# The router of an expert layer run in two parts, with a second PSUM bank for turning back

## The chip, the cores and the metric

One NeuronCore of one Trainium2 chip runs the whole program in one launch. The metric is the device time in microseconds (us). Engines are named PE (TensorE), ACT (ScalarE), DVE (VectorE), POOL (GpSimd) and SP (SyncE, which issues the DMAs).

## The reference

Input x is (4, 64, 56, 56). A 7x7 neighbourhood convolution with computed weights is added to it; then come, over tokens of 64 channels (4 images of 3136 tokens), an attention with gates and a mixture of 8 experts, of which each token takes 2:

```python
x = x + conv(group_norm(x))
t = to_tokens(x)
t = t + attn(layer_norm(t))        # r * x + f * z with gates z, r, f
t = t + ffn(layer_norm(t))

def ffn(xf):
    top_w, top_i = lax.top_k(xf @ Wg + bg, 2)
    top_w = softmax(top_w)
    w_dense = sum(one_hot(top_i, 8) * top_w[..., None], axis=1)
    for e in range(8):
        h = gelu(xf @ W1[e] + b1[e])          # 64 -> 256
        out = out + w_dense[:, e:e+1] * (h @ W2[e] + b2[e])
```

## The kernel before

Three stages follow each other: the convolution, the attention, and `gates_and_experts`, which the change touches. Two images share the 128 partitions (a pair, t = 0 or 1). A pair's 3136 tokens are 25 tiles of 128 (the last has 64) in 7 groups of 4 (`NT`, `NG`, `GROUP`), and for the matmuls 7 chunks of 448 (`NCH`, `CH`).

The order of the work is written by hand: each engine has its own program, and semaphores are the only ties. The **front** is a loop of 14 turns, i = 0 to 13 (`FRONT`), for pair 0. Turn i does, where the index exists:

- the gates of chunk i (PE L1712 and L1726, ACT tanh L1906, DVE `residual_of_gates` L2006 to L2009);
- group i - 3: turn tokens to rows (PE `turn` L1743), copy and squares (ACT L1916, L1921), variance (DVE L2019, L2021), its root (POOL L2185), and a turn later the normalising step (DVE L2027);
- group i - 6: turn back (PE `turn_back`, transposes L1757), copy and half-precision cast (ACT L1927, L1929), and a turn later on DVE `lower` (L2034), which subtracts the cast from the bank to get the low half;
- group i - 7: the router's logits (PE `logits`, L1765), 16 columns per tile.

All groups of pair 0 are turned back through one bank, `ps[:, 4]`, so the transposes of group g wait for `lower` of group g - 1 (semaphore `split`). `ps[:, 5]` takes the logits. When groups 0 to 3 are lowered, SP stacks their halves with four DMAs; the first hidden matmuls wait for these (`stacked`).

Behind the loop DVE runs the router over all 50 rows (25 tiles, 2 images) of 8 logits: `biased` (L2043, two pieces), `largest` (L2052), `ranked` (L2057 to L2059), `first_expert` (L2062, L2063), `largest` and `ranked` again, `second_expert` (L2067, L2068). Each but the last of these waits for the one before (`link`). ACT makes the share with one tanh (`share`, L1934), and DVE the weights (`weights`, L2073 to L2077), which raise `w_done`.

Then come 28 **units**, a chunk of one image each, in four parts (`ep`) of four hidden tiles. For each part PE does eight hidden matmuls (L1849, two per tile), then the weights of the previous part, spread over the partitions (L1839), and the previous part's eight output matmuls (L1826); ACT does the GELUs (L1984), DVE copies the spread weights (L2159) and multiplies (L2166), POOL adds the parts (L2229). Other work is put between by a function `aside` on each engine. In units 0 and 1 that is, for pair 0, the turning of the weights, one group in a part: PE `turn_weights` (transposes L1775 into bank `side` = `ps[:, 3]`), ACT a half-precision copy (`weights_half`, L1939), DVE the correction (`weights_out`, L2083, raises `w_out`). The bank is one, so group g's transposes wait for `weights_out` of group g - 1:

```python
def turn_weights(t, g):
    pe.wait_ge(w_done, t + 1)
    if g >= 1:
        pe.wait_ge(w_out, t * NG + g)
```

`turn_weights` stands between a part's hidden matmuls and the spreading. On DVE, what `aside(u, ep)` does stands behind the multiplication of that part. DVE also does the gates of two chunks of pair 1 there: chunk 0 ahead of unit 0, chunk 1 behind its part 0.

Of the kernel before, what the change touches and what calls it, by code (L numbers as in the profile page):

```python
# [14 lines left out]
ALU = mybir.AluOpType  # L15
# [1453 lines left out]
def gates_and_experts(nc, tok, ffn_c, wa, xhat, xT, attn, tres, in_t, t1_dram, rden_dram, total, out):  # L1469
# [8 lines left out]
    with ExitStack() as ctx:  # L1478
# [15 lines left out]
        FRONT = NG + BACK_D + 1  # L1494
        ffn = sb("ffn", [128, FFN_N])
# [71 lines left out]
        def back_bank(t, g):  # L1567

            return ps[:, 4] if t == 0 else side

        def logit_bank(t):

            return ps[:, 5] if t == 0 else side
# [45 lines left out]

        W_TURNS = [((SECOND_AT + 5 + (g + 2) // 4, 2 * ((g + 2) % 4)), g) for g in range(NG)]  # L1620
# [13 lines left out]
        def rows_of(g):  # L1634
            return slice(2 * GROUP * g, min(R, 2 * GROUP * (g + 1)))

# [26 lines left out]
        with nc.Block() as block:  # L1663
# [37 lines left out]
            def _(pe):  # L1701
# [59 lines left out]
                def logits(t, g):  # L1761
                    pe.wait_ge(back_out, t * NG + g + 1 if t == 0 else 2 * NG)
                    for n in group_tiles(g):
                        w = tile_tokens(n)
                        ins = pe.matmul(logit_bank(t)[0:w, 16 * n:16 * n + 16], xhat[:, t, n * TT:n * TT + w],  # L1765
# [3 lines left out]
                def turn_weights(t, g):  # L1769
                    pe.wait_ge(w_done, t + 1)  # L1770
# [125 lines left out]
            def _(act):  # L1896
# [58 lines left out]
                share(0)  # L1955
                act.wait_ge(wt_zero, 2)

                def aside(u, j):
# [4 lines left out]
                    if u < 2 and p % 2 == 0 and 4 * u + p // 2 < NG:  # L1963
                        weights_half(0, 4 * u + p // 2)
# [6 lines left out]
                    if (u, p) == (SECOND_AT + 5, 2):  # L1971
                        share(1)
# [19 lines left out]
            def _(v):  # L1992
# [44 lines left out]
                def biased(t):  # L2037

                    v.wait_ge(logits_done, (t + 1) * NG)
                    for a, w in ((0, NT - 1), (NT - 1, NT)):  # L2040
                        p = TT if a == 0 else LAST
                        bg = mat("bg", 0, 2 * E)[0:p].unsqueeze(1).broadcast_to([p, w - a, 2 * E])
                        ins = v.tensor_tensor(lg[0:p, 2 * a:2 * w, :].rearrange("p (n i) e -> p n (i e)", i=2),  # L2043
                                              logit_bank(t)[0:p, 16 * a:16 * w].rearrange("p (n c) -> p n c", c=16),
                                              bg, ALU.add)
                    link(ins)

                def wide_best(i):
                    return best[:, i, :].unsqueeze(2).broadcast_to([128, R, E])

                def largest(i):
                    link(v.tensor_reduce(best[:, i, :], lg[:, :, :], AX.X, ALU.max))  # L2052
# [348 lines left out]
```

## Time and profile before

| | us |
|---|---|
| median of 3 runs | 1922.78 (1921.21 to 1923.12) |
| profiled execution | 1925.18 |
| its span, first to last instruction | 1923.4 |
| PE busy | 1703.0 (89%) |
| DVE busy | 1200.9 (62%) |
| ACT busy | 1175.9 (61%) |
| POOL busy | 701.8 (36%) |
| `gates_and_experts` begins at | 1391.5 |
| first matmul of unit 0 at | 1442.8 |

Busy shares are means over stages with different limits. Times in a timeline are us from the span's start; "idle before" in square brackets is the time in which the engine had nothing to do, with what ended it. A row can merge neighbouring instructions (x4); its time is from the first start to the last end. PEclk is the clock granted to TensorE as a share of 2.4 GHz.

### The profile page before, as it was taken

Reading aid. Unit: us, or ns where it says so; the run is one execution under the profiler, and the core shown is the slowest. Engines: PE = TensorE matmul, PEld = TensorE weight load, DVE = VectorE, ACT = ScalarE, POOL = GpSimd, SP = SyncE. Lnnn points to the kernel's source line nnn. Section 1 sums busy time; section 2 is a strip of 40 time slices with the busy share of each in tenths; the row PEclk is TensorE's granted clock in tenths of the full one; section 3 lists DMA queues with packets and bytes.
Section 4 is the critical chain, followed back from the end, with each engine's and each line's share of the span. In section 5 each row is a group of like instructions: output and inputs, shape, how many; then the busy total and the mean of one; then the engine's idle time right before and its main releaser. Section 6 shows DMA issues by size and latency. Waiting matters only on the chain. (4 is left out here: it accounts for less than half of the span.)

```text
span 1923.4 us, 34033 instructions
## 1 busy us (share of the span) xinstructions
PE 1703.0 (89%) x13237; PEld 643.3 (33%) x13237; DVE 1200.9 (62%) x1814; ACT 1175.9 (61%) x1605; POOL 701.8 (36%) x401
## 2 busy tenths in 40 slices
PE   6468778778766789999999999999998999999998
PEld 3011111111112544444443444344353334433333
DVE  3239999999987676666656656666275445553343
ACT  3889999999943445444544545444465456565664
POOL 0888988988848310000000000000131114422222
PEclk9899999999988899999999999999998999999999
DMA  2221201201212310000000000100030000010000
GB/s 101 84 103 47 85 34 52 85 35 52 85 33 103 120 34 16 16 16 16 16 16 11 15 16 14 49 16 16 16 108 14 5 8 6 8 42 8 10 8 10
DMA packets 27713, 73.35 MB, mean 38 GB/s; under 512 B 6968, under 2 KB 16184, under 8 KB 26160
## 3 DMA queue, kind: packets, MB, share of 16 engines
q1 hardware_dynamic: 27424, 70.38, 11.3%
q8 instruction: 101, 1.65, 0.4%
q10 hardware_dynamic: 144, 0.96, 0.1%
q14 instruction: 44, 0.36, 0.1%
HBM read 47.91 MB, written 13.62 MB: 32 GB/s over the span
## 5 line engine op out<-in xcount | busy, mean ns | idle before, releaser
L1441 DVE TENSOR_REDUCE at_mpart<-at_ps_m 128x1 f32<-128x384 f32 (+3 forms) x800 | 396.1, 556 | 165.1 <-PE at_ps_m L1119 164.6
L1274 ACT ACTIVATE at_prob<-at_ps_s 128x896 f32<-128x896 f32 x336 | 305.0, 917 | 315.4 <-PE at_ps_s L1137 307.2
L424 POOL TENSOR_TENSOR cm_diff<-front 128x1792 f32<-128x1792 f32 x98 | 320.4, 3273 | 65.0 <-PE cm_ps_hid L608 33.1
L489 DVE TENSOR_TENSOR cm_prod<-cm_ps_ev,win 128x1792 f32<-128x1792 f32 x168 | 333.5, 2018 | 14.5 <-PE cm_ps_acc L654 6.1
L1984 ACT ACTIVATE ge_hid<-ge_ps,ffn 128x448 f32<-128x448 f32 x448 | 249.3, 633 | 123.0 <-PE ge_ps L1849 122.9
L1158 PE MATMUL at_ps_a<-at_prob,win 128*64 128x448 f32 x1344 | 290.0, 552 | 0.0
L1137 PE MATMUL at_ps_s<-vh,front 64*128 64x448 f16 x1344 | 250.6, 350 | 13.1 <-ACT at_prob L1274 7.8
L654 PE MATMUL cm_ps_acc<-cm_prod,cst 128*32 128x504 f32 x1456 | 201.7, 628 | 63.3 <-DVE cm_prod L489 28.2
L1137 PE MATMUL at_ps_s<-vl,front 64*128 64x448 f16 x1344 | 249.9, 349 | 0.0
L1050 POOL TENSOR_TENSOR attn<-attn 64x448 f32<-64x448 f32 x27 | 30.4, 1126 | 482.6 <-DMA attn<-attn 482.6
L1826 PE MATMUL ge_ps<-ge_hid,ffn 128*64 128x448 f32 x896 | 194.6, 555 | 0.5 <-DVE ge_part L2166 0.4
L529 ACT ACTIVATE cm_hid<-cm_ps_hid,cst 128x1792 f32<-128x1792 f32 x98 | 171.0, 1745 | 0.0
L1119 PE MATMUL at_ps_m<-front,vh 64*128 64x384 f16 (+3 forms) x800 | 156.4, 334 | 9.6 <-DVE at_mpart L1441 8.7
L1849 PE MATMUL ge_ps<-attn,w1h 128*128 128x448 f16 (+1 forms) x448 | 160.8, 359 | 0.0
L1849 PE MATMUL ge_ps<-attn,w1l 128*128 128x448 f16 (+1 forms) x448 | 159.7, 357 | 0.0
L2159 DVE COPY ge_wide<-ge_ps 128x448 f32<-128x448 f32 x112 | 69.9, 624 | 134.6 <-PE ge_ps L1839 134.2
L522 ACT ACTIVATE cm_diff<-cm_diff 128x1792 f32<-128x1792 f32 x98 | 147.9, 1509 | 7.7 <-POOL cm_diff L424 7.7
L608 PE MATMUL cm_ps_hid<-cm_diff,cst 32*32 32x448 f32 x2744 | 105.4, 569 | 49.3 <-ACT cm_hid L529 37.6
L431 POOL TENSOR_TENSOR cm_lg<-cm_lg,cm_topb 128x448 f32<-128x448 f32 x98 | 115.4, 1183 | 48.8 <-DVE cm_topb L477 48.8
L2166 DVE SCALAR_TENSOR_TENSOR ge_part<-ge_ps,ffn,ge_wide 128x448 f32<-128x448 f32 x112 | 76.4, 682 | 77.7 <-PE ge_ps L1826 76.1
L1158 PEld LDWEIGHTS at_ps_a<-at_prob,win 128*64 128x64 f32 x1344 | 81.7, 136 | 121.8 <-issue 94.3
L2229 POOL TENSOR_TENSOR cout<-ge_part 128x448 f32<-128x448 f32 x28 | 32.1, 1145 | 246.2 <-DVE ge_part L2166 246.2
(251 smaller groups left out, 2004.0 us busy)
## 6 DMA issues: line engine op xcount, KB each, us to landing
win<-x_dram SPq DMA_DIRECT2D x28, 868.0 KB
at_rden<-rden_dram SPq DMA_DIRECT2D x27, 224.0 KB, 3.3
x_dram<-win SPq DMA_DIRECT2D x4, 962.0 KB
conv_out<-cout SPq DMA_DIRECT2D x28, 112.0 KB, 3.8
win<-x SPq DMA_DIRECT2D x2, 1568.0 KB, 12.2
t_dram<-front SPq DMA_DIRECT2D x2, 1568.0 KB, 6.8
attn<-attn SPq DMA_DIRECT2D x28, 112.0 KB, 2.3
front<-t_dram SPq DMA_DIRECT2D x2, 1568.0 KB, 9.8
```

The source lines that it names most:

```text
L424: pool.tensor_tensor(diff[:, s % ND, 0:n, :].rearrange("p n (r c) -> p n r c", c=W), a.rearrange("p n (r c) -> p n r c", c=W), b, ALU.subt ...
L489: v.tensor_tensor(halves_of(s)[:, hs, :, 0:CH].rearrange("p s (r c) -> p s r c", c=W), ev.rearrange("p s (r c) -> p s r c", c=W), window_o ...
L529: act.activation(hid[0:n, s % 2, :, :], ps_hid[0:n, :, 0:CH], ACT.Relu, bias=vec("t2")[0:n]).then_inc(hrelu_done, 1)
L654: ins = pe.matmul(ps_acc[32 * r:32 * r + 32, hs, 0:CH + EXT], mat("tap_in", 32), halves_of(s)[:, hs, r, :], start=(k == 0), stop=(k == STE ...
L1119: pe.matmul(ps_m[0:w, j % RB, 0:n], queries, xs[rows, b, kb * KEYS:kb * KEYS + n], start=True, stop=True, tile_position=(64 * half, 0)).th ...
L1137: ins = pe.matmul(bank[:, a, :], xs[rows, m, at:at + TT], half[rows, m, columns_of(k)], start=(part + h == 0), stop=(part + h == 2), tile_ ...
L1158: ins = pe.matmul(ps_a[64 * a:64 * a + 64, at], xT[:, m // 2, key, 64 * i:64 * i + 64], moving, start=(s == 0), stop=(s == SL - 1), tile_p ...
L1274: act.activation(prob_of(s)[0:w, 0:a, :], ps_s[0:w, (s + 1 - par) % 2, 0:a, 0:CH], ACT.Exp).then_inc(exp_done, 1)
L1441: v.tensor_reduce(mpart[0:w, a, part:part + 1], ps_m[0:w, j % RB, 0:rough_columns(e)], AX.X, ALU.max).then_inc(rough_max, 1)
L1826: ins = pe.matmul(out_bank(b, k, ep)[64 * a:64 * a + 64, 0:CH], mat("w2", n, C), hid[:, j % NHB, :], start=(h == 0), stop=(h == 1), tile_p ...
L1849: ins = pe.matmul(hidden_bank(j)[:, 0:CH], w[:, n * 128:(n + 1) * 128], own16[b // 2][:, b % 2, columns_of(k)], start=(h == 0), stop=(h == 1))
L1984: act.activation(hid[:, j % NHB, :], hidden_bank(j)[:, 0:CH], ACT.Gelu, bias=mat("b1", n, 1)).then_inc(gelu_done, 1)
```

## The change

The router of pair 0 is run in two parts. Rows 0 to 31 (groups 0 to 3, 16 tiles) are the early part: bias and first maximum in turn 11 of the front, the ranking and first expert in turn 12, the rest behind the loop. Rows 32 to 49 (9 tiles) are the late part: bias behind the loop, the rest in `aside` of unit 0, behind parts 1, 2 and 3; ACT takes the late share behind the second GELU of unit 1. `w_done` counts 1 for the early weights, 2 for the late ones and 3 for those of pair 1, which is otherwise as before. Groups 3 and 5 are turned back through bank 3 (`side`), the others through bank 4, and the transposes of groups 3 to 6 wait for one `lower` less. The logits of groups 4 to 6 go to bank 2. The turning of the weights of groups 4 to 6 comes one part later in unit 1.

```diff
+        EARLY_GROUPS, SIDE_BACK = 4, (3, 5)
+        EARLY_TILES = EARLY_GROUPS * GROUP
...
         def back_bank(t, g):
-            return ps[:, 4] if t == 0 else side
-
-        def logit_bank(t):
-
-            return ps[:, 5] if t == 0 else side
+            if t == 0:
+                return side if g in SIDE_BACK else ps[:, 4]
+            return side
+
+        def logit_bank(t, g=0):
+
+            if t == 0:
+                return ps[:, 5] if g < EARLY_GROUPS else ps[:, 2]
+            return side
         ffn_in = sem("ge_ffn_in")
...
+        FIRST_W_TURNS = [((0, 2 * g) if g < EARLY_GROUPS else (1, 2 * (g - EARLY_GROUPS) + 2), g) for g in range(NG)]
         W_TURNS = [((SECOND_AT + 5 + (g + 2) // 4, 2 * ((g + 2) % 4)), g) for g in range(NG)]
...
+        ALL_ROWS = slice(0, R)
+        EARLY_ROWS, LATE_ROWS = slice(0, 2 * EARLY_TILES), slice(2 * EARLY_TILES, R)
...
                 def turn_back(t, g):
                     pe.wait_ge(normed, t * NG + g + 1)
-                    if g >= 1 and t == 0:
+                    if t == 0 and g >= min(SIDE_BACK):
+                        if g == min(SIDE_BACK):
+                            pe.wait_ge(tanh_done, 3 * PLAIN)
+                        pe.wait_ge(split, g - 1)
+                    elif g >= 1 and t == 0:
                         pe.wait_ge(split, g)
                     elif g >= 1:
...
                 def turn_weights(t, g):
-                    pe.wait_ge(w_done, t + 1)
+                    pe.wait_ge(w_done, 3 if t else 1 if g < EARLY_GROUPS else 2)
                     if g >= 1:
                         pe.wait_ge(w_out, t * NG + g)
...
                 def aside(u, p):
-                    if u < 2 and p % 2 == 0 and 4 * u + p // 2 < NG:
-                        turn_weights(0, 4 * u + p // 2)
+                    for at, g in FIRST_W_TURNS:
+                        if (u, p) == at:
+                            turn_weights(0, g)
...
-                def share(t):
-                    act.wait_ge(diff_done, t + 1)
-                    act.activation(best[:, 2, :], best[:, 1, :], ACT.Tanh, scale=0.5).then_inc(share_done, 1)
+                def share(n, rows):
+                    act.wait_ge(diff_done, n)
+                    act.activation(best[:, 2, rows], best[:, 1, rows], ACT.Tanh, scale=0.5).then_inc(share_done, 1)
...
-                share(0)
+                share(1, EARLY_ROWS)
...
                     if (u, p) == (SECOND_AT + 5, 2):
-                        share(1)
+                        share(3, ALL_ROWS)
+                    if (u, p) == (1, 0):
+                        share(2, LATE_ROWS)
...
-                def biased(t):
-                    v.wait_ge(logits_done, (t + 1) * NG)
-                    for a, w in ((0, NT - 1), (NT - 1, NT)):
-                        p = TT if a == 0 else LAST
+                def biased(t, groups):
+                    v.wait_ge(logits_done, t * NG + groups[-1] + 1)
+                    tiles = range(GROUP * groups[0], group_tiles(groups[-1])[-1] + 1)
+                    cuts = [(tiles[0], tiles[-1] + 1)]
+                    if tiles[-1] == NT - 1:
+                        cuts = [(tiles[0], NT - 1), (NT - 1, NT)]
+                    for a, w in cuts:
+                        p = tile_tokens(a)
                         bg = mat("bg", 0, 2 * E)[0:p].unsqueeze(1).broadcast_to([p, w - a, 2 * E])
                         ins = v.tensor_tensor(lg[0:p, 2 * a:2 * w, :].rearrange("p (n i) e -> p n (i e)", i=2),
-                                              logit_bank(t)[0:p, 16 * a:16 * w].rearrange("p (n c) -> p n c", c=16),
-                                              bg, ALU.add)
+                                              logit_bank(t, groups[-1])[0:p, 16 * a:16 * w]
+                                              .rearrange("p (n c) -> p n c", c=16), bg, ALU.add)
                     link(ins)
-                def wide_best(i):
-                    return best[:, i, :].unsqueeze(2).broadcast_to([128, R, E])
...
+                def largest(i, rows):
+                    link(v.tensor_reduce(best[:, i, rows], lg[:, rows, :], AX.X, ALU.max))
...
+                    if i == BACK_D + 1 + EARLY_GROUPS:
+                        v.wait_ge(divided, 1)
+                        biased(0, range(EARLY_GROUPS))
+                        largest(0, EARLY_ROWS)
+                    if i == BACK_D + 2 + EARLY_GROUPS:
+                        ranked(0, EARLY_ROWS)
+                        first_expert(EARLY_ROWS)
+                biased(0, range(EARLY_GROUPS, NG))
+                largest(1, EARLY_ROWS)
+                ranked(1, EARLY_ROWS)
+                second_expert(EARLY_ROWS)
+                weights(1, EARLY_ROWS)
                 v.wait_ge(wt_zero, 2)
                 residual_of_gates(1, 0)
                 weights_out(0, 0)
...
-                    if 1 <= EP * u + ep + 1 < NG:
-                        weights_out(0, EP * u + ep + 1)
+                    if (u, ep) == (0, 1):
+                        largest(0, LATE_ROWS)
+                        ranked(0, LATE_ROWS)
+                    if (u, ep) == (0, 2):
+                        first_expert(LATE_ROWS)
+                        largest(1, LATE_ROWS)
+                        ranked(1, LATE_ROWS)
+                        second_expert(LATE_ROWS)
+                    if (u, ep) == (0, 3):
+                        weights(2, LATE_ROWS)
+                    for at, g in FIRST_W_TURNS:
+                        if (u, ep) == (at[0], at[1] // 2 - 1):
+                            weights_out(0, g)
```

`ranked`, `first_expert`, `second_expert` and `weights` take rows in the same way as `largest`. The line numbers of the changed file are higher: L2034 is L2052 there, L2043 is L2065, L2052 to L2059 are L2074 to L2081, L2062 and L2063 are L2084 and L2085, L2067 and L2068 are L2089 and L2090, L2073 to L2077 are L2096 to L2100, L2083 is L2106, L2159 is L2196 and L2166 is L2203.

DVE at the end of the front's loop, before: from `lower` of group 3 (`attn<-ge_ps,attn`) to the router's second operation.

```order
L2034 TENSOR_TENSOR attn<-ge_ps,attn 128x512
L2027 TENSOR_TENSOR win<-win,ge_rstd 64x128
L2034 TENSOR_TENSOR attn<-ge_ps,attn 128x512 x2
L2034 TENSOR_TENSOR attn<-ge_ps,attn 128x64
L2043 TENSOR_TENSOR ge_lg<-ge_ps,ffn 128x384
L2043 TENSOR_TENSOR ge_lg<-ge_ps,ffn 64x16
L2052 TENSOR_REDUCE ge_best<-ge_lg 128x50
L2057 TENSOR_TENSOR ge_eq<-ge_lg,ge_best 128x400
```

The same place now, to `first_expert` of the early part:

```order
L2052 TENSOR_TENSOR attn<-ge_ps,attn 128x512
L2045 TENSOR_TENSOR win<-win,ge_rstd 64x128
L2052 TENSOR_TENSOR attn<-ge_ps,attn 128x512
L2065 TENSOR_TENSOR ge_lg<-ge_ps,ffn 128x256
L2074 TENSOR_REDUCE ge_best<-ge_lg 128x32
L2052 TENSOR_TENSOR attn<-ge_ps,attn 128x512
L2079 TENSOR_TENSOR ge_eq<-ge_lg,ge_best 128x256
L2080 TENSOR_TENSOR ge_eq<-ge_eq,ffn 128x256
L2081 TENSOR_REDUCE ge_best<-ge_eq 128x32
L2084 TENSOR_TENSOR ge_one<-ge_eq,ge_best 128x256
L2085 SCALAR_TENSOR_TENSOR ge_lg<-ge_one,ge_lg 128x256
```

Seven operations on 32 rows have come between `lower` of group 4, that of group 5 and that of group 6.

DVE in unit 0, from the product of part 1 to the product of part 3, before:

```order
L2166 SCALAR_TENSOR_TENSOR ge_part<-ge_ps,ffn,ge_wide 128x448
L2083 TENSOR_TENSOR wt<-ge_ps,wt 16x512
L2159 COPY ge_wide<-ge_ps 128x448
L2166 SCALAR_TENSOR_TENSOR ge_part<-ge_ps,ffn,ge_wide 128x448
L2083 TENSOR_TENSOR wt<-ge_ps,wt 16x512
L2159 COPY ge_wide<-ge_ps 128x448
L2166 SCALAR_TENSOR_TENSOR ge_part<-ge_ps,ffn,ge_wide 128x448
```

Now, from the product of part 1 (`ge_part`) to the first operation behind that of part 2:

```order
L2203 SCALAR_TENSOR_TENSOR ge_part<-ge_ps,ffn,ge_wide 128x448
L2074 TENSOR_REDUCE ge_best<-ge_lg 128x18
L2079 TENSOR_TENSOR ge_eq<-ge_lg,ge_best 128x144
L2080 TENSOR_TENSOR ge_eq<-ge_eq,ffn 128x144
L2081 TENSOR_REDUCE ge_best<-ge_eq 128x18
L2106 TENSOR_TENSOR wt<-ge_ps,wt 16x512
L2196 COPY ge_wide<-ge_ps 128x448
L2203 SCALAR_TENSOR_TENSOR ge_part<-ge_ps,ffn,ge_wide 128x448
L2084 TENSOR_TENSOR ge_one<-ge_eq,ge_best 128x144
```

and further on, from the last part of the ranking behind part 2 to the copy for unit 1:

```order
L2089 TENSOR_TENSOR ge_eq<-ge_eq,ge_best 128x144
L2090 TENSOR_TENSOR ge_best<-ge_best 128x18
L2106 TENSOR_TENSOR wt<-ge_ps,wt 16x512
L2196 COPY ge_wide<-ge_ps 128x448
L2203 SCALAR_TENSOR_TENSOR ge_part<-ge_ps,ffn,ge_wide 128x448
L2096 TENSOR_SCALAR ge_best<-ge_best 128x18
L2097 TENSOR_SCALAR ge_best<-ge_best 128x18
L2098 TENSOR_TENSOR ge_one<-ge_one,ge_best 128x144
L2099 TENSOR_TENSOR ge_eq<-ge_eq,ge_best 128x144
L2100 TENSOR_TENSOR ge_lg<-ge_one,ge_eq 128x144
L2196 COPY ge_wide<-ge_ps 128x448
```

Four operations on 18 rows stand ahead of the correction `wt` behind part 1, eight behind part 2, and behind part 3 the five of the late weights in place of a correction.

## Rows read from the trace of the kernel before

**Rows 1.** The page: the span, and PE's busy tenths in 40 slices.
```profile
span 1923.4 us, 34033 instructions
...
PE   6468778778766789999999999999998999999998
```

**Rows 2.** Busy time by stretch: us, then busy us of each engine, clock, DMA share.
```profile
core 0: us, PE busy (x) PEld busy (x) DVE busy (x) ACT busy (x) POOL busy (x), PEclk, DMA share, GB/s
...
1440.00:1441.00 1.00, 0.65 (x3) 0.56 (x4) 0.20 (x1) 0.28 (x2) 0.00 (x0) 0.50 0.01 0
...
1446.00:1452.80 6.80, 0.00 (x0) 0.00 (x0) 6.15 (x14) 2.25 (x4) 0.00 (x0) 0.75 0.00 0
1452.80:1457.00 4.20, 4.16 (x15) 1.89 (x16) 2.99 (x5) 3.09 (x6) 0.00 (x0) 0.52 0.00 0
...
1463.60:1467.10 3.50, 3.50 (x11) 0.78 (x9) 0.62 (x1) 1.62 (x3) 0.00 (x0) 0.51 0.00 0
1467.10:1480.00 12.90, 12.90 (x67) 5.01 (x65) 6.56 (x10) 8.33 (x15) 3.40 (x3) 1.00 0.00 1
```

**Rows 3.** Timeline of PE, end of the front: start us, us, engine, line, instruction.
```profile
1429.41 0.43 PE L1743 MATMUL ge_ps<-tok,front 128*64 128x128 f32 x2
1431.61 0.63 PE L1757 MATMUL ge_ps<-tok,win 128*128 128x128 f32 x4 [1.76 <-DVE attn L2034]
...
1434.21 1.09 PE L1757 MATMUL ge_ps<-tok,win 128*128 128x128 f32 x4 [1.18 <-DVE attn L2034]
```

**Rows 4.** Timeline of ACT, end of the front and beginning of unit 0.
```profile
1432.27 0.58 ACT L1927 COPY win<-ge_ps 128x512 f32<-128x512 f32 x1 [1.65 <-PE ge_ps L1757]
1432.75 0.59 ACT L1929 CAST attn<-ge_ps 128x512 f16<-128x512 f32 x1
1435.34 0.58 ACT L1927 COPY win<-ge_ps 128x512 f32<-128x512 f32 x1 [1.99 <-PE ge_ps L1757]
...
1450.79 1.28 ACT L1984 ACT_TABLE_LOAD   x1
```

**Rows 5.** Timeline of DVE, end of the front and router.
```profile
1430.78 0.68 DVE L2034 TENSOR_TENSOR attn<-ge_ps,attn 128x512 f16<-128x512 f32 x1
...
1432.39 0.69 DVE L2027 TENSOR_TENSOR win<-win,ge_rstd 128x512 f32<-128x512 f32 x1 [0.55 <-POOL ge_rstd L2185]
...
1442.94 0.63 DVE L2043 TENSOR_TENSOR ge_lg<-ge_ps,ffn 128x384 f32<-128x384 f32 x2 [1.63 <-PE ge_ps L1765]
1443.60 0.57 DVE L2052 TENSOR_REDUCE ge_best<-ge_lg 128x50 f32<-128x400 f32 x1
...
1450.28 0.21 DVE L2068 TENSOR_TENSOR ge_best<-ge_best 128x50 f32<-128x50 f32 x1
...
1452.21 0.57 DVE L2077 TENSOR_TENSOR ge_lg<-ge_one,ge_eq 128x400 f32<-128x400 f32 x1
```

**Rows 6.** Timeline of PE in units 0 and 1.
```profile
1452.85 1.02 PE L1775 MATMUL ge_ps<-tok,ge_lg 128*16 128x128 f32 x4 [6.92 <-DVE ge_lg L2077]
...
1463.18 0.60 PE L1775 MATMUL ge_ps<-tok,ge_lg 128*16 128x128 f32 x4 [2.36 <-DVE wt L2083]
...
1464.04 3.23 PE L1826 MATMUL ge_ps<-ge_hid,ffn 128*64 128x448 f32 x8
...
1468.54 0.35 PE L1849 MATMUL ge_ps<-attn,w1l 128*128 128x448 f16 x1
1468.86 0.60 PE L1775 MATMUL ge_ps<-tok,ge_lg 128*16 128x128 f32 x4
...
1476.92 0.60 PE L1775 MATMUL ge_ps<-tok,ge_lg 128*16 128x128 f32 x4
```

**Rows 7.** The chain that ended last, in order of time, unit 0.
```profile
1453.87 2.99 PE ge_ps L1849 x8
```

**Rows 8.** Timeline of DVE, unit 0 parts 1 to 3.
```profile
1468.03 0.68 DVE L2083 TENSOR_TENSOR wt<-ge_ps,wt 16x512 f16<-16x512 f32 x1
...
1473.71 0.62 DVE L2159 COPY ge_wide<-ge_ps 128x448 f32<-128x448 f32 x1 [0.97 <-PE ge_ps L1839]
1475.38 0.68 DVE L2166 SCALAR_TENSOR_TENSOR ge_part<-ge_ps,ffn,ge_wide 128x448 f32<-128x448 f32 x1 [1.04 <-PE ge_ps L1826]
```

More of the change, by code:

```diff
@@ L2070, in weights, with wide_best @@
-                def weights(t):
-                    v.wait_ge(share_done, t + 1)
-                    v.tensor_scalar(best[:, 0, :], best[:, 2, :], -0.5, 0.5, ALU.mult, ALU.add)
-                    link(v.tensor_scalar(best[:, 1, :], best[:, 2, :], 0.5, 0.5, ALU.mult, ALU.add))
-                    v.tensor_tensor(one1[:, :, :], one1[:, :, :], wide_best(0), ALU.mult)
-                    link(v.tensor_tensor(eq[:, :, :], eq[:, :, :], wide_best(1), ALU.mult))
-                    v.tensor_tensor(lg[:, :, :], one1[:, :, :], eq[:, :, :], ALU.add).then_inc(w_done, 1)
+                def wide_best(i, rows):
+                    return best[:, i, rows].unsqueeze(2).broadcast_to([128, rows.stop - rows.start, E])
@@ new lines, in largest, with ranked @@
+                def largest(i, rows):
+                    link(v.tensor_reduce(best[:, i, rows], lg[:, rows, :], AX.X, ALU.max))
+                def ranked(i, rows):
+                    rank = mat("rank", 0, E).unsqueeze(1).broadcast_to([128, rows.stop - rows.start, E])
+                    link(v.tensor_tensor(eq[:, rows, :], lg[:, rows, :], wide_best(i, rows), ALU.is_equal))
+                    link(v.tensor_tensor(eq[:, rows, :], eq[:, rows, :], rank, ALU.mult))
+                    link(v.tensor_reduce(best[:, 3, rows], eq[:, rows, :], AX.X, ALU.max))
@@ new lines, in first_expert, with second_expert @@
+                def first_expert(rows):
+                    link(v.tensor_tensor(one1[:, rows, :], eq[:, rows, :], wide_best(3, rows), ALU.is_equal))
+                    link(v.scalar_tensor_tensor(out=lg[:, rows, :], in0=one1[:, rows, :], scalar=-3.0e38,
+                                                in1=lg[:, rows, :], op0=ALU.mult, op1=ALU.add))
+                def second_expert(rows):
+                    link(v.tensor_tensor(eq[:, rows, :], eq[:, rows, :], wide_best(3, rows), ALU.is_equal))
+                    v.tensor_tensor(best[:, 1, rows], best[:, 1, rows], best[:, 0, rows],
+                                    ALU.subtract).then_inc(diff_done, 1)
@@ new lines, in weights @@
+                def weights(n, rows):
+                    v.wait_ge(share_done, n)
+                    v.tensor_scalar(best[:, 0, rows], best[:, 2, rows], -0.5, 0.5, ALU.mult, ALU.add)
+                    link(v.tensor_scalar(best[:, 1, rows], best[:, 2, rows], 0.5, 0.5, ALU.mult, ALU.add))
+                    v.tensor_tensor(one1[:, rows, :], one1[:, rows, :], wide_best(0, rows), ALU.mult)
+                    link(v.tensor_tensor(eq[:, rows, :], eq[:, rows, :], wide_best(1, rows), ALU.mult))
+                    v.tensor_tensor(lg[:, rows, :], one1[:, rows, :], eq[:, rows, :], ALU.add).then_inc(w_done, 1)
@@ L2135, in aside @@
                     if (u, ep) == (n + 3, 3):
-                        biased(1)
-                        largest(0)
+                        biased(1, range(NG))
+                        largest(0, ALL_ROWS)
                     if (u, ep) == (n + 4, 0):
-                        ranked(0)
+                        ranked(0, ALL_ROWS)
                     if (u, ep) == (n + 4, 1):
-                        first_expert()
-                        largest(1)
+                        first_expert(ALL_ROWS)
+                        largest(1, ALL_ROWS)
                     if (u, ep) == (n + 4, 2):
-                        ranked(1)
+                        ranked(1, ALL_ROWS)
                     if (u, ep) == (n + 4, 3):
-                        second_expert()
+                        second_expert(ALL_ROWS)
                     if (u, ep) == (n + 5, 0):
-                        weights(1)
+                        weights(3, ALL_ROWS)
                     for at, g in W_TURNS:
```

30 lines of the change are left out of this document (4 added, 26 removed).

## The prediction

> **What bounds the kernel now.** I read the page first. TensorE (PE) is busy in nine tenths or more of nearly every slice behind the attention stage, so from the expert units on every microsecond taken from or given to TensorE's queue moves the end [rows 1]. Then the table by stretch, around the gates' front: in 1446.0 to 1452.8 TensorE is busy for 0.00 us while VectorE (DVE) works for 6.15 [rows 2]. That is the hole the change aims at: the router runs alone. Then the timelines of the three engines across the hole, to see what each operation waits for, and last units 0 and 1, since what leaves the hole goes there.
>
> The front's end is a chain and then a chain. First the turning back: transposes of a group on TensorE, a copy and a cast on ScalarE (ACT), a subtraction on VectorE (line 2034), and only then the next group's transposes, because all groups use one bank. From one group's transposes (1431.61) to the next (1434.21) that is 2.6 us [rows 3]; in between stand the copy at 1432.27 and the cast at 1432.75 [rows 4]. VectorE reads the last logits at 1442.94. Second the router: operations on 50 rows of logits by 8 experts, each waiting for the one before, eleven of them between 1443.60 and 1450.28, so 0.61 us apart, the last at 1452.21 [rows 5]; the first transposes of weights start at 1452.85 after 6.92 us of idle time [rows 6].
>
> **The change, part by part.**
>
> *A second bank.* Groups 3 and 5 now go to another bank, so the transposes of group g (3 to 6) wait for the subtraction of group g-2, not g-1. Group 4's transposes can then start where group 3's did, 1431.61, since they need the subtraction at 1430.78 [rows 3, 5]. Group 3's own go at about 1429.7, right behind the last turn at 1429.41. VectorE is then held by the normalising step at 1432.39, which waits for GpSimd [rows 5] and does not move: the subtraction of group 3 starts at 1433.05, right behind it, and that of group 4 at 1433.95, behind the short last normalising step. Group 5's transposes start behind the former, at 1433.85; its cast is done 0.66 + 0.48 + 0.59 = 1.73 us later at full clock, or 1.13 + 0.48 + 0.59 = 2.2 at half [rows 3, 4]: 1435.6 to 1436.05. The logits end on TensorE at about 1436.5 to 1439, and nothing is likely to wait for them.
>
> *The router for 16 tiles.* An operation on 400 elements takes 0.57 us, one on 50 takes 0.21 [rows 5]. That gives 1.03 ns per element on 0.16 us. So I estimate 0.42 us for 256 elements and 0.31 for 144, with the gap of 0.03 between linked ones 0.455 and 0.34. The Trainium skill, "VectorE: DVE Perf Modes", section "The TRN2 errata — SBUF-src ops pay a fixed extra latency per instruction", speaks against such a split: each instruction pays a fixed latency and tiles should have 512 elements or more. By that rule the halves would cost nearly what the whole costs, which is the third rival below; the fixed part that the two rows give is 0.16 us of 0.57, so I go by the rows.
>
> VectorE's queue then reads: subtraction of group 4 to 1434.6; bias and largest (2 x 0.455) to 1435.5; subtraction of group 5, 0.69, from 1435.6 (half clock: 1436.1) to 1436.3 (1436.8); five operations of 0.455 to 1438.6 (1439.1); subtraction of group 6, 0.25; bias of the late part in two pieces, 0.45 (it was 0.66, [rows 5]); five operations of 0.455 to 1441.6 (1442.1). There stands the small subtraction that was at 1450.28 [rows 5]. I take 1441.8, so 8.5 us earlier. Behind it the way to the first transposes was 1452.85 - 1450.28 = 2.57 us and has three operations of 256 instead of 400 elements, 3 x 0.15 = 0.45 less [rows 5, 6]. The first transposes start **8.9 us earlier**, at 1443.9.
>
> What else could hold them: the first eight hidden matmuls stand ahead of them and need the stacked halves, whose transfers were over before 1440.0 (DMA share 0.01 from there, [rows 2]) and are now issued no later. From 1439.7 the matmuls take 3.0 us at half clock [rows 7]: done at 1442.7, before 1443.9. ScalarE loads its table (1.28 us, [rows 4]) right behind the early share, in the same distance to the weights as now. So both move along.
>
> *The late part in unit 0, first wait.* VectorE now does four operations of 0.34 (1.36 us) behind part 1, ahead of the correction of the third group's weights (line 2083, at 1468.03). TensorE's transposes of the fourth group wait for it: they start at 1468.86, 0.15 us after it ends, and TensorE was free at 1468.73, so there is no slack [rows 6, 8]. **+1.4 us.**
>
> *Second wait.* Behind part 2 come seven operations of 0.34 and a small one, 2.56 us. Now VectorE is idle for 0.97 us before the copy at 1473.71 and for 1.04 before part 3 at 1475.38 [rows 8]. So part 3 comes 2.56 - 0.97 - 1.04 = 0.55 late and ends at 1476.65 in the old times, with nobody waiting for it. Then the weights of the late groups: 0.3 + 0.23 + 0.34 + 0.38, some 1.25 us until TensorE can go, 1477.95. The transposes of group 4 were moved one turn on, to where group 5's stand, 1476.92 [rows 6]. **+1.0 us.** ScalarE's late share waits in its queue for VectorE until 1474.65 and holds back two GELUs by 0.9 us; the hidden matmuls behind them have 0.3 us or more left, so I cost it at nothing; without that slack it would be 0.9 at most. It loads no table, since tanh runs among the GELUs of later units and the one load stands at 1450.79 [rows 4].
>
> *Clock.* After the hole TensorE runs at half clock: 0.52 from 1452.8 to 1457.0, and again 0.51 from 1463.6 to 1467.1, behind an idle stretch of 2.36 us, where eight matmuls took 3.23 us; with a granted clock of 1.00 the stretch from 1467.1 is full of the same work [rows 2, 6]. The hole shrinks from 6.9 us to 1 to 2. Bounds: both stretches at full speed give back 4.2/2 + 3.5/2 = 3.8 us on TensorE, less where VectorE and ScalarE bound unit 0, so about 2.5; one more stretch of that length costs 1.75. I take 0.5 us of gain, near nothing, because the idle 2.36 us stays and two small ones are added.
>
> **Sum:** 8.9 - 1.4 - 1.0 + 0.5 = 7.0 us less. The profiled execution took 1925.18 us for its span of 1923.4 and stands 2.4 us above the median of 1922.78; it becomes 1918.2, the median **1915.8**. A measurement can tell about 0.2%, 3.8 us, from no change.
>
> **Rivals.**
>
> 1. *The clock comes back (0.20).* With the hole gone, the hidden matmuls at 1439.7 and the work from 1443.9 are close enough for full clock, and the stretch at 1464 isn't low either: 2.5 us instead of 0.5, so 1913.8, or 1913 with a shorter turning back. For: at 1457.0 full clock came back after 4.2 us of work [rows 2]. Against: the idle 2.36 us.
> 2. *The bank gives nothing (0.08).* If the turning back keeps its pace, because ScalarE or the low clock holds it, the last logits are read at 1442.9 as now. Then the late bias and five operations end at 1445.65, 4.6 us sooner, 5.1 with the shorter tail, less 2.4 of waits: 2.7, so 1920.1. Against: the transposes waited for line 2034 in each turn [rows 3].
> 3. *Halves cost as much as wholes (0.04).* Then each of the 13 early operations up to the weights costs 0.15 more (2.0 us), the first wait 1.0 more and the second 1.5 more: 7.0 - 4.5, so 1920.3. By the page's rule on fixed latency this would be the case; the 0.21 us of 50 elements is against it.
> 4. *The waits cost more (0.13).* The late share holds back GELUs and these TensorE, or units 0 and 1 run a stretch longer at half clock: 2 to 3 us more, 1918.3.
> 5. *Slower: TensorE stays at half clock through units 0 and 1 (0.03).* It has its place from 1443.9 on, where idle stretches of 2.4, 1.4 and 1.0 us now follow each other. The stretch from 1467.1 to 1480.0 is 12.9 us of solid work [rows 2]; at half clock it and the 4.2 us at full clock before 1463.6 would add 17 us, so 1933. It decides from 7 us of full-speed work on that runs at half clock. The Trainium skill, "TensorE: Matmul & The Clock Gate", section "HAM oscillation — how this bites in real kernels", says that waits recurring between bursts of matmuls put the engine back at the low clock each time; by that the two new waits would cost more than their length. Against it here: behind the 2.36 us the low clock held 3.5 us of work, and then the full one came back and stayed [rows 2].
>
> My forecast's own case has 0.52.
>
> **How the numbers follow.** The main case reaches from 1914.8 to 1917.5 by the half-clock ends and the late share. With rival 1 below and rival 4 above the range is 1913.0 to 1918.9, which leaves out rivals 2, 3, 5 and a little noise (the runs before spread by 1.9 us). Faster by over 0.2% means under 1918.9: the main case, rival 1 and most of rival 4, 0.83. Within 0.2%: rivals 2, 3, the rest of 4, 0.13. Slower 0.04.
>
> **What would show it.** First transposes of weights some 9 us earlier, with 1 to 2 us of idle time before them, at the point where the small subtraction ended 2.1 us before. Subtractions of groups 4 and 5 under 3 us apart. TensorE idle 1.4 us before the fourth group's transposes and 1.0 before the fifth's, both put down to VectorE. A gap of 6 us left in the hole, or a third low stretch of the clock, would make the prediction wrong.

## The result, and the profile after

The changed kernel takes 1919.53 us in the median of 20 runs (1916.69 to 1924.34), the kernel before 1923.09 in 20 runs beside it (1917.93 to 1928.34). The ratio is 0.9982, with a 95% interval of 0.9974 to 0.9991: 3.6 us or 0.18% less, about half of the 7.0 us forecast and outside the range that ended at 1918.9. A second measurement on another occasion gave 0.9985 (0.9977 to 0.9994). The gain is real but lies at the bound of what I had called telling.

The profiled execution took 1918.84 us for a span of 1917.0, 6.4 less than before. Part of that is no work of the change: the stage starts at 1389.3, where it started at 1391.5 before. From the stage's first matmul to the end it is 527.7 us against 531.9, 4.2 less. I use this **stage length** below, since the part ahead of it is the same code in every kernel here and its length varied by 7 us between the profiled executions.

The page, to compare with [rows 1]:

```profile
span 1917.0 us, 34055 instructions
...
PE   6468778778766789999999999999998999999998
```

The front went as forecast. VectorE's timeline, columns as in [rows 5]; L2052 is the subtraction of the low half, L2090 the small subtraction:

```profile
1428.57 0.69 DVE L2052 TENSOR_TENSOR attn<-ge_ps,attn 128x512 f16<-128x512 f32 x1
...
1430.79 0.68 DVE L2052 TENSOR_TENSOR attn<-ge_ps,attn 128x512 f16<-128x512 f32 x1
...
1431.59 0.68 DVE L2052 TENSOR_TENSOR attn<-ge_ps,attn 128x512 f16<-128x512 f32 x1
1432.19 0.41 DVE L2065 TENSOR_TENSOR ge_lg<-ge_ps,ffn 128x256 f32<-128x256 f32 x1
...
1433.92 0.69 DVE L2052 TENSOR_TENSOR attn<-ge_ps,attn 128x512 f16<-128x512 f32 x1 [0.87 <-ACT attn L1944]
...
1439.62 0.19 DVE L2090 TENSOR_TENSOR ge_best<-ge_best 128x32 f32<-128x32 f32 x1
```

Add 2.2 us to compare with the times before. The subtractions of groups 3, 4 and 5 stand 0.8 and 2.3 us apart where they stood 3.07 apart, the early half of the router lies between them, and the small subtraction comes at 1441.8, which is the forecast to the tenth (it was at 1450.28).

TensorE in units 0 and 1, to compare with [rows 6]:

```profile
1438.42 0.53 PE L1864 MATMUL ge_ps<-attn,w1h 128*128 128x448 f16 x1 [1.75 <-DMA attn<-attn]
...
1441.68 1.02 PE L1789 MATMUL ge_ps<-tok,ge_lg 128*16 128x128 f32 x4
...
1451.34 1.01 PE L1789 MATMUL ge_ps<-tok,ge_lg 128*16 128x128 f32 x4 [2.36 <-DVE wt L2106]
...
1458.95 0.60 PE L1789 MATMUL ge_ps<-tok,ge_lg 128*16 128x128 f32 x4 [2.03 <-DVE wt L2106]
...
1466.25 0.36 PE L1864 MATMUL ge_ps<-attn,w1h 128*128 128x448 f16 x1 [0.52 <-ACT ge_hid L2002]
...
1469.56 0.60 PE L1789 MATMUL ge_ps<-tok,ge_lg 128*16 128x128 f32 x4 [2.24 <-DVE ge_lg L2100]
...
1478.77 0.21 PE L1789 MATMUL ge_ps<-tok,ge_lg 64*16 64x64 f32 x1 [0.49 <-DVE wt L2106]
```

The first transposes are 11.17 us earlier, 8.96 after the 2.2 are taken off. Of the idle stretches, the 2.36 us was there before. The 2.03 and 2.24 are the two waits I had costed at 1.4 and 1.0. The 0.52 is a hidden matmul waiting for a GELU, and the 0.49 stands before the last group, whose correction now lies behind one more step of VectorE.

The 1.75 us is new and was not forecast: the first hidden matmuls wait for the stacked halves and start at 1440.6 in the old times, where I had 1439.7. They end 0.1 us before the first transposes, which have no idle time ahead of them (I had said 1 to 2 us). It cost nothing here, but a router shorter still would meet these matmuls.

The ledger, from the second set of hidden matmuls in unit 0 (1453.66 before, 1442.50 after) to the first of unit 2 (1487.22, 1480.86), part by part as the starts of each part's hidden matmuls give it:

| part that begins with | before | after | difference |
|---|---|---|---|
| unit 0, part 1 | 5.48 | 4.79 | -0.69, half clock ends sooner |
| part 2 | 8.06 | 7.94 | -0.12 |
| part 3 | 4.03 | 6.10 | +2.07, first wait |
| unit 1, part 0 | 4.03 | 3.46 | -0.57, transposes moved away |
| part 1 | 4.78 | 7.90 | +3.12, second wait and the GELU |
| part 2 | 3.72 | 3.90 | +0.18 |
| part 3 | 3.46 | 4.27 | +0.81, moved transposes and the 0.49 |

Together +4.80, against 8.95 won before them: 4.15 of the 4.2 us.

Why the waits are long stands in VectorE's rows behind parts 1, 2 and 3 of unit 0, to compare with [rows 8]:

```profile
1455.96 0.29 DVE L2074 TENSOR_REDUCE ge_best<-ge_lg 128x18 f32<-128x144 f32 x1
1456.28 1.13 DVE L2079 TENSOR_TENSOR ge_eq<-ge_lg,ge_best 128x144 f32<-128x144 f32 x1
1457.45 0.31 DVE L2080 TENSOR_TENSOR ge_eq<-ge_eq,ffn 128x144 f32<-128x144 f32 x1
...
1462.38 1.13 DVE L2085 SCALAR_TENSOR_TENSOR ge_lg<-ge_one,ge_lg 128x144 f32<-128x144 f32 x1
...
1467.77 1.18 DVE L2098 TENSOR_TENSOR ge_one<-ge_one,ge_best 128x144 f32<-128x144 f32 x1
```

and in GpSimd's rows of the same stretch:

```profile
1456.12 1.13 POOL L2266 TENSOR_TENSOR cout<-ge_part 128x448 f32<-128x448 f32 x1 [25.32 <-DVE ge_part L2203]
1462.21 1.13 POOL L2266 TENSOR_TENSOR cout<-cout,ge_part 128x448 f32<-128x448 f32 x1 [4.96 <-DVE ge_part L2203]
1467.65 1.13 POOL L2266 TENSOR_TENSOR cout<-cout,ge_part 128x448 f32<-128x448 f32 x1 [4.31 <-DVE ge_part L2203]
```

Three operations on 144 elements take 1.13 to 1.18 us where their neighbours take 0.31, and each ends 0.16 to 0.17 us after a GpSimd addition: 1457.41 after 1457.25, 1463.51 after 1463.34, 1468.95 after 1468.78. The first of the late operations (L2074, one input) isn't touched, and it had started 0.16 us before the addition. The product `ge_part`, VectorE's own, releases the addition, so what VectorE does right behind such a product meets it.

### The profile page after: what moved, and what is told of

Its sections match the earlier page's. It is cut to its first block and busy times, and to the rows that moved or that the text cites. A ratio compares the mean times of both kernels' runs of the same rounds, so it can differ in the third digit from the quotient of the medians.

```text
span 1917.0 us, 34055 instructions
## 1 busy us (share of the span) xinstructions
PE 1696.6 (89%) x13237; PEld 641.6 (33%) x13237; DVE 1207.8 (63%) x1832; ACT 1176.6 (61%) x1606; POOL 698.8 (36%) x401
## 5 line engine op out<-in xcount | busy, mean ns | idle before, releaser
L2196 DVE COPY ge_wide<-ge_ps 128x448 f32<-128x448 f32 x112 | 69.9, 624 | 133.6 <-PE ge_ps L1854 133.2
L2203 DVE SCALAR_TENSOR_TENSOR ge_part<-ge_ps,ffn,ge_wide 128x448 f32<-128x448 f32 x112 | 76.4, 682 | 76.2 <-PE ge_ps L1841 74.5
```

## The experiments

Theories after the result. **A**: the front gave its 9 us, and the miss is in units 0 and 1 alone: VectorE operations with two inputs in SBUF are held by GpSimd's additions, and what TensorE and ScalarE wait for stands behind them in VectorE's queue. **B**: the two parts of the change don't add up, or the split isn't worth what I took it for. **C**: the long operations are long by themselves, or the time comes back later whatever is done.

**The bank alone.** The edit on the changed kernel: the router whole behind the loop, all its operations over 50 rows, the turning of the weights as before.

```diff
-                    if i == BACK_D + 1 + EARLY_GROUPS:
-                        v.wait_ge(divided, 1)
-                        biased(0, range(EARLY_GROUPS))
-                        largest(0, EARLY_ROWS)
...
-                biased(0, range(EARLY_GROUPS, NG))
-                largest(1, EARLY_ROWS)
+                v.wait_ge(divided, 1)
+                biased(0, range(NG))
+                largest(0, ALL_ROWS)
```

> Only the second bank of the change: the router, the tail and units 0 and 1 as before. Theory (the front's gain is real, 4 us of it from turning back, 5 from the split router, and the split gives its part back in units 0 and 1): last logits end about 4 us earlier, as in the changed kernel, the first transposes of weights 3.9 us earlier, no new waits, so 1923.1 - 3.9 = 1919.2, the same as the whole change. Rival (the split is worth what was forecast, and the change lost on something else): then this kernel is well above the changed one. A second rival, the bank gives nothing: 1923.

Measured: 1920.03, ratio 0.9978 (0.9965 to 0.9991). The stage is 528.4 us long, 3.5 less than before, and the first transposes come 57.4 us into it; it was 61.3 before:

```profile
1447.37 1.02 PE L1789 MATMUL ge_ps<-tok,ge_lg 128*16 128x128 f32 x4 [5.04 <-DVE ge_lg L2098]
```

So a second bank, which costs nothing in the units, gives the same as the whole change, as far as the intervals can tell. As the change was written, the split router paid for itself and no more.

**The split alone.** All groups turn back through one bank again.

```diff
-                return side if g in SIDE_BACK else ps[:, 4]
+                return ps[:, 4]
...
-                    if t == 0 and g >= min(SIDE_BACK):
-                        if g == min(SIDE_BACK):
-                            pe.wait_ge(tanh_done, 3 * PLAIN)
-                        pe.wait_ge(split, g - 1)
-                    elif g >= 1 and t == 0:
+                    if g >= 1 and t == 0:
```

> Only the split router: all groups turned back through one bank and waiting as before; the logits of groups 4 to 6 still go to the other bank. Theory: the last logits are read at the old 1442.9, the small subtraction of the early rows comes 4.7 us earlier, the weights 5.1; the waits in units 0 and 1 cost 5.5 as in the changed kernel, the clock gives some 0.7: 1922.8, no change. Rival, waits cost only the forecast 2.4: 1920.

Measured: 1922.91, ratio 1.0001 (0.9986 to 1.0016), stage 531.6: no change. In its trace the first transposes come 56.2 us into the stage, 5.1 earlier than before, and TensorE then waits 2.03 and 2.24 us as in the changed kernel. Rival B in its second form holds: the split isn't worth what I took it for, for the reason that A names.

**The corrections first.** Behind parts 1 and 2 of unit 0 the correction of the weights stands ahead of the late operations.

```diff
+                    for at, g in FIRST_W_TURNS:
+                        if (u, ep) == (at[0], at[1] // 2 - 1):
+                            weights_out(0, g)
                     if (u, ep) == (0, 1):
                         largest(0, LATE_ROWS)
                         ranked(0, LATE_ROWS)
```

> The changed kernel with the correction of the weights ahead of the late router's operations behind parts 1 and 2 of unit 0. Theory (a VectorE operation with two SBUF inputs that starts during GpSimd's addition ends only with it, one with a PSUM input does not): TensorE's 2.0 us of idle time before the fourth group's transposes goes to under 0.2; the correction, 0.68 us, covers most of the addition, so the stretched operation takes 0.5 instead of 1.13; the wait before group 4's transposes stays within 0.5 of its 2.2. 1919.5 - 2.0 to 2.6 = 1917.2. Rival (the long operations are long by themselves, for their broadcast input): they stay at 1.13 us wherever they stand, and the gain is 2.0 at most with part 2 later by it.

Measured: 1916.78, ratio 0.9967 (0.9954 to 0.9980), close to the 1917.2 expected; the profiled execution accounts for less of it, as the end of this section says. VectorE behind part 1, then behind part 2, then behind part 3:

```profile
1451.25 0.68 DVE L2106 TENSOR_TENSOR wt<-ge_ps,wt 16x512 f16<-16x512 f32 x1
...
1452.30 0.31 DVE L2079 TENSOR_TENSOR ge_eq<-ge_lg,ge_best 128x144 f32<-128x144 f32 x1
...
1455.99 0.63 DVE L2084 TENSOR_TENSOR ge_one<-ge_eq,ge_best 128x144 f32<-128x144 f32 x1
1456.66 0.31 DVE L2085 SCALAR_TENSOR_TENSOR ge_lg<-ge_one,ge_lg 128x144 f32<-128x144 f32 x1
...
1460.75 1.18 DVE L2098 TENSOR_TENSOR ge_one<-ge_one,ge_best 128x144 f32<-128x144 f32 x1
```

```profile
1451.30 1.13 POOL L2266 TENSOR_TENSOR cout<-ge_part 128x448 f32<-128x448 f32 x1 [25.29 <-DVE ge_part L2203]
1455.33 1.13 POOL L2266 TENSOR_TENSOR cout<-cout,ge_part 128x448 f32<-128x448 f32 x1 [2.90 <-DVE ge_part L2203]
```

The correction, which reads PSUM and SBUF, runs in its usual 0.68 us beside the addition at 1451.30. It had started 0.05 us earlier, so this alone doesn't show that such an operation is never held. The kernel before has a product, also with an input in PSUM, that starts within a GpSimd operation and takes its usual time:

```profile
1684.48 1.16 POOL L2194 TENSOR_TENSOR attn<-win,attn 128x512 f16<-128x512 f32 x1
```

```profile
1684.54 0.68 DVE L2166 SCALAR_TENSOR_TENSOR ge_part<-ge_ps,ffn,ge_wide 128x448 f32<-128x448 f32 x1
```

L2079 and L2085, which took 1.13, are at 0.31. L2084, which took 0.30 in the changed kernel, now starts during an addition and ends 0.16 after it. L2098, which still stands right behind a product, still takes 1.18. Place decides, not the operation. The transposes of group 3 (1452.08) have no idle time ahead of them.

The stage of this execution is 527.2 us long, only 0.5 less than the changed kernel's. The 2.0 us are gone from part 3 of unit 0, but part 1 of unit 1 takes 9.46 us where it took 7.90, nearly all of it by the clock: behind a wait of 1.76 us TensorE ran at half clock once more (0.64 from 1462.5 to 1467.3), and eight matmuls of 1.72 us took 3.19.

```profile
1463.27 3.19 PE L1841 MATMUL ge_ps<-ge_hid,ffn 128*64 128x448 f32 x8
```

So the median is 2.75 us under the changed kernel's, with intervals of the two ratios that overlap a little, and the one profile shows how the wait went but not the whole of that gain.

**GpSimd held back.** Unit 0's additions wait for the late weights.

```diff
+                        if not before and n == 0:
+                            pool.wait_ge(w_done, 2)
                         pool.wait_ge(part_done, u * EP + n + 2)
```

> The changed kernel with GpSimd's three additions of unit 0 held back until the late weights are done. Theory: the three operations of 1.13 to 1.18 us in unit 0 (second, sixth and third of the late ones) go to 0.31, and TensorE's two long waits shrink by 0.8 each, 2.0 to 1.2 and 2.2 to about 0.6 to 1.4; the additions, 3.4 us, then run behind the late weights and the folding in unit 1 waits for them. Rival: the operations stay at 1.13.

Measured: 1919.47 in one run, stage 527.2. All late operations take 0.30 or 0.31 us:

```profile
1457.43 0.31 DVE L2079 TENSOR_TENSOR ge_eq<-ge_lg,ge_best 128x144 f32<-128x144 f32 x1
...
1462.70 0.31 DVE L2085 SCALAR_TENSOR_TENSOR ge_lg<-ge_one,ge_lg 128x144 f32<-128x144 f32 x1
...
1467.28 0.31 DVE L2098 TENSOR_TENSOR ge_one<-ge_one,ge_best 128x144 f32<-128x144 f32 x1
```

and TensorE's two waits are 1.21 and 1.37 us:

```profile
1459.28 0.60 PE L1789 MATMUL ge_ps<-tok,ge_lg 128*16 128x128 f32 x4 [1.21 <-DVE wt L2106]
...
1468.20 0.60 PE L1789 MATMUL ge_ps<-tok,ge_lg 128*16 128x128 f32 x4 [1.37 <-DVE ge_lg L2100]
...
1471.96 0.97 PE L1898 MATMUL ge_ps<-cout,tok 128*64 128x448 f32 x2 [1.31 <-POOL cout L2268]
```

Together that is 2.6 where I had 1.4 and 1.0, and no hidden matmul waits for a GELU. The stage is only 0.5 us shorter all the same, since TensorE now waits 1.31 us for the additions, at the matmuls that fold the finished sums in unit 1 (L1898). With this the collision is shown from both sides: it goes when VectorE's operation moves, and when GpSimd's does.

**The change once more**, beside the next two.

> The changed kernel itself once more, beside the next two on one chip: 0.998 of before, 1919 to 1920, as measured.

Measured: 1920.49, ratio 0.9985 (0.9977 to 0.9994), with the same idle stretches (2.36, 2.04, 0.53, 2.24, 0.49).

**Catching up in the front.** The bank, the early half of the router in VectorE's idle time, then the late rows through the same six operations, and the second half over all rows; nothing in the units.

```diff
                 biased(0, range(EARLY_GROUPS, NG))
-                largest(1, EARLY_ROWS)
-                ranked(1, EARLY_ROWS)
-                second_expert(EARLY_ROWS)
-                weights(1, EARLY_ROWS)
+                largest(0, LATE_ROWS)
+                ranked(0, LATE_ROWS)
+                first_expert(LATE_ROWS)
+                largest(1, ALL_ROWS)
+                ranked(1, ALL_ROWS)
+                second_expert(ALL_ROWS)
+                weights(1, ALL_ROWS)
```

> The second bank, and the first half of the router (bias, maximum, ranking, first expert) for the 16 tiles early as in the change; the late rows then go through the same six operations right behind the loop (0.34 us each), and the second half and the weights run over all 50 rows. Units 0 and 1 as before. Theory (VectorE's idle time in the turning back hides the early half; nothing is left for units 0 and 1): in the changed kernel's times the small subtraction comes at 1436.95 + 0.4 + 6 x 0.34 + 5 x 0.605 = 1442.4 and the first transposes 2.5 later at 1445.0, against 1441.7 there and 1450.6 before: 5.7 us earlier than before, no waits in the units: 1923.0 - 5.7 = 1917.3, so 2 us below the change. Rival (the whole router must be split to gain): no better than the bank alone, 1919 to 1920.

Measured: 1919.37, ratio 0.9977 (0.9967 to 0.9987). The trace does what was expected: the first transposes 55.7 us into the stage, 5.7 earlier than before, and the stage 525.6 us long, 6.3 less. The timing says 4.2 less, with 2.5 to 6.3 in its interval. I had expected 5.7. The stage is 2.1 us shorter than the changed kernel's, but their ratios, 0.9977 and 0.9985, have intervals that overlap, so the timing doesn't decide which is better.

**The late part spread.** All corrections ahead, six late operations behind part 1 and six behind part 2, ACT's late share two GELUs later, and the turning of groups 4 to 6 later.

```diff
+        FIRST_W_TURNS = [((0, 0), 0), ((0, 2), 1), ((0, 4), 2), ((0, 6), 3), ((1, 3), 4), ((1, 6), 5), ((2, 0), 6)]
+        FIRST_OUT = [((0, 0), 1), ((0, 1), 2), ((0, 2), 3), ((1, 1), 4), ((1, 2), 5), ((1, 3), 6)]
...
-                    if (u, p) == (1, 0):
+                    if (u, p) == (1, 1):
                         share(2, LATE_ROWS)
```

> The changed kernel with the late router spread so that no wait should be left: the corrections of the weights ahead of it, six late operations behind part 1, six behind part 2, ACT's late share behind the fourth GELU of unit 1 and not the second, and the turning of groups 4 to 6 at the end of part 1 and in part 3 of unit 1 and in part 0 of unit 2. Theory (the miss lies in units 0 and 1 alone: 2.0, 2.2, 0.8 and 0.5 us): idle time of TensorE before the transposes of groups 3 and 4 under 0.2 each, no GELU held, some 0.5 us at the gates of unit 2, which need group 6 corrected: 9 us from the front nearly whole, 1923.0 - 9 + 0.6 = 1914.6. Rival (the time is lost again later, TensorE's work in units bounds it): 1917 as with weights_first.

Measured: **1912.92**, ratio 0.9945 (0.9931 to 0.9959): 10.6 us less than before and 7.6 less than the change beside it, and 1.7 better than expected. TensorE's idle stretches of more than 0.3 us from 1441.5 on, all of them (line numbers are one higher in this kernel):

```profile
1450.27 0.60 PE L1790 MATMUL ge_ps<-tok,ge_lg 128*16 128x128 f32 x4 [2.36 <-DVE wt L2107]
1470.49 0.60 PE L1790 MATMUL ge_ps<-tok,ge_lg 128*16 128x128 f32 x4 [0.49 <-DVE wt L2107]
1477.72 0.97 PE L1723 MATMUL ge_ps<-win,tok 64*64 64x448 f32 x4 [1.03 <-DVE wt L2107]
```

The stage is 522.1 us long, 9.8 less than before. That is the front's 9.0, minus 1.5 of new idle time, and 2.3 from the clock: 0.7 because the first half clock ends sooner, as in the changed kernel, and 1.6 because in this execution no stretch at half clock follows the 2.36 us. The next kernel, the same up to there, had such a stretch, so the 1.6 us can't be put down to the new order.

```profile
1429.40:1442.90 13.50, 11.07 (x43) 7.33 (x43) 11.79 (x30) 5.96 (x13) 0.37 (x1) 0.50 0.52 119
1442.90:1480.00 37.10, 33.14 (x166) 12.38 (x166) 22.95 (x46) 21.36 (x41) 6.81 (x6) 1.00 0.02 4
```

C falls with this: nothing comes back later.

**The spread with the early share.** ACT's late share behind the second GELU, as in the change.

> The spread kernel with ACT's late share behind the second GELU of unit 1, as in the change. Theory: the share waits for VectorE's small subtraction and holds the third and fourth GELU by some 2 us, and TensorE's hidden matmuls wait for these 0.3 to 0.8 us as in the changed kernel. Rival (the hold was due to the stretched operations alone): TensorE doesn't wait there.

Measured: 1915.29 in one run, stage 523.8. ScalarE is idle for 1.79 us ahead of the share:

```profile
1463.11 0.22 ACT L1950 ACTIVATE ge_best<-ge_best 128x18 f32<-128x18 f32 x1 [1.79 <-DVE ge_best L2091]
```

From group 3's transposes to group 4's it is 10.30 us against 10.12 in the spread kernel, and TensorE has no idle stretch there. So the hold is there, but costs 0.2 us and not 0.3 to 0.8; in the changed kernel it cost more because the stretched operation made it longer (ACT idle 2.38 us; with the additions held back 1.56, and no matmul waited). Most of the 1.7 us between the two stages is a stretch at half clock behind the 2.36 us that the spread kernel's execution didn't have.

**The gates last.** Behind part 0 of unit 0 the correction also goes ahead of the gates of pair 1, first in the spread kernel and then, alone, in the kernel before.

```diff
-                    if (u, ep) == (0, 0):
-                        residual_of_gates(1, 1)
                     if 1 <= EP * u + ep + 1 < NG:
                         weights_out(0, EP * u + ep + 1)
+                    if (u, ep) == (0, 0):
+                        residual_of_gates(1, 1)
```

> The spread kernel, and behind part 0 of unit 0 the correction of group 1's weights stands ahead of the gates of pair 1's chunk 1 (four VectorE operations, 2.5 us) and not behind them. Theory (what TensorE waits for in units 0 and 1 is only the order in VectorE's queue): the idle 2.36 us before the third group's transposes goes to under 0.2, part 1 comes up to 0.5 later for nobody: 2.3 us less than the spread kernel, 1923.0 - 10.6 - 2.3 = 1910. Rival (the gates then push the copy and part 1 back so far that TensorE waits for these): 1912 to 1913, as the spread kernel.

> The kernel before with only that exchange of two steps. Same theory: 2.3 us less idle time, and the stretch of half clock that followed it (8 matmuls in 3.23 us where full clock takes 1.72) becomes shorter or goes: 1923.2 - 2.3 - 0 to 1.5 = 1920. Rival: no change, 1923.

Measured: 1911.62, ratio 0.9942 (0.9922 to 0.9962) for the first, 1921.58, 0.9990 (0.9976 to 1.0005) for the second. The 2.36 us are gone in both (in the second the third group's transposes start at 1458.39 with no idle time), and behind them 0.49 us has come before the fourth group's:

```profile
1462.95 0.60 PE L1775 MATMUL ge_ps<-tok,ge_lg 128*16 128x128 f32 x4 [0.49 <-DVE wt L2083]
```

The stages are 521.0 and 528.4 us long, 1.1 less than spread and 3.5 less than before. In the timing neither difference stands clear of noise. The waits moved as expected; how much time that gives is left open.

## Why the prediction was wrong

- *The second bank*: right. The subtractions came where they were forecast, and the bank alone gave 3.5 us of stage.
- *The split router's price per operation*: right. 256 elements took 0.42 us and 144 took 0.31, as the two rows gave; the rival by which halves cost as much as wholes fell. That a fixed latency makes them so was my reading; the section that I named for it does not state it.
- *First transposes 8.9 us earlier*: 8.96. The matmuls ahead of them came 0.9 later than forecast, for the DMA, and left 0.1 us.
- *First wait, +1.4 us*: **failed, it cost 2.07**. The order in the queue and the missing slack were right; with the additions held back the idle time was 1.21. What was missing is one operation of 1.13 us that I had priced at 0.34 with its gap.
- *Second wait, +1.0 us, and the GELUs at nothing*: **failed, together 3.1**. Two operations stretched by 0.8 and 0.9 us stand ahead of the late weights, and the first of them holds the share, the share the GELUs and these the hidden matmuls. The hidden matmuls lost 0.8. My bound of 0.9, which I hadn't taken, fits that by luck: the slack that I had counted on was there, since none of them waits when the additions are held back, and the stretched operation used it up.
- *Transposes one turn on for nothing*: **missed**. Group 6's wait for group 5's correction now includes VectorE's residual of unit 0, 0.5 us.
- *Clock, 0.5 us of gain*: 0.8. The idle 2.36 us was again followed by half clock (0.61 from 1450.4 to 1453.9), and no third stretch came.

In sum 8.95 + 0.8 - 5.6 = 4.15, where I had 8.9 + 0.5 - 2.4 = 7.0. The order of things was right, and the units' waits cost more than double, for a mechanism that I had left out. Of the 3.2 us too few, the collision is 2.5 (0.8 and 0.9 of the two waits, 0.8 by the GELUs) and the moved transposes some 0.4. Rival 4 named the place and 2 to 3 us, and I gave it 0.13; of its two causes the longer half clock did not come, and the GELUs were a quarter of the miss.

The kernel before had shown it, and I hadn't asked. Its trace has the router of pair 1 among its units. Three of its rows, two of VectorE's and one of GpSimd's:

```profile
1674.37 0.56 DVE L2062 TENSOR_TENSOR ge_one<-ge_eq,ge_best 128x400 f32<-128x400 f32 x1
1674.97 1.40 DVE L2063 SCALAR_TENSOR_TENSOR ge_lg<-ge_one,ge_lg 128x400 f32<-128x400 f32 x1
```

```profile
1674.53 1.40 POOL L2229 TENSOR_TENSOR cout<-ge_part 128x448 f32<-128x448 f32 x1 [5.41 <-DVE ge_part L2166]
```

The same instruction took 0.574 us in the front. I priced the late operations by the front, where GpSimd is idle, and moved them to where it isn't. The Trainium skill states the rule in "SBUF — State Buffer", section "SBUF: two separate sides": a VectorE instruction with two SBUF inputs, or one in a mode that uses two ports, and a GpSimd instruction that reads SBUF share a pair of ports under an exclusive lock, and whichever comes second is blocked for the whole of the other.

The trace agrees nearly. The held operations of 144 elements end 0.16 to 0.17 us behind the addition and that of 400 elements 0.44, each 0.13 to 0.15 us sooner than its own time (0.31 and 0.57) would give, and one with a PSUM input isn't held.

It works the other way round too. Of 84 such additions in the kernel before nine take 1.22 to 1.45 us and not 1.13 to 1.15, and each of the nine starts while VectorE runs an operation with two SBUF inputs, as the one at 1674.53 does. Nor are two inputs needed: a TENSOR_SCALAR of 128x8 with one input (L2021), 0.17 us alone, took 0.61 at 1605.01, where it ended 0.02 us behind an addition.

## What to carry to other kernels

Before work is moved beside other engines, look for the same instruction already running there: the least and the greatest duration of one line, not its mean, show what it costs in that company. Behind an engine's product that releases GpSimd, put first what others wait for and what reads PSUM, and operations that the additions hold last. And test the parts of a change apart: here one part gave as much as both together and the other lost in the units what it had won in the front, until its late steps were put in another order.

## What the runs showed of the hardware that I had not expected

The lock between VectorE and GpSimd, above, at these sizes: up to 0.87 us on an operation of 0.31. GpSimd's addition keeps its 1.13 us meanwhile, unless VectorE's operation had started first: then it takes up to 1.45. And the stretches at half clock differ between executions of nearly the same work: the same idle time, 2.35 or 2.36 us, was followed by one in the changed kernel and in the spread kernel with the early share, and not in the spread kernel, which is 1.4 us of the difference between the last two. What decides it no run here shows.
